# Gated cross-attention on one core: all transposes of batch 0 in one row, and two other reorderings

## The chip, the cores and the metric

The kernel runs on one core of one Trainium2 chip. The metric is the device time of one execution in microseconds. TensorE (PE) multiplies matrices and writes the PSUM banks; VectorE (DVE), ScalarE (ACT) and GpSimd (POOL) do the elementwise work; SyncE (SP) issues nearly all transfers.

## The reference

All data is float32, with B = 4 batches, N = 512 rows, M = 512 memory rows, D = 512 and a memory width of 256.

```python
memory_proj = jnp.einsum('bme,de->bmd', memory, W_mem)
scores = jnp.einsum('bnd,bmd->bnm', hidden_states, memory_proj) / jnp.sqrt(jnp.float32(D))
attn = jax.nn.softmax(scores, axis=-1)
memory_context = jnp.einsum('bnm,bmd->bnd', attn, memory_proj)
gate_input = jnp.concatenate([hidden_states, memory_context], axis=-1)
gate = jax.nn.sigmoid(jnp.einsum('bnf,df->bnd', gate_input, W_gate) + b_gate)
fused = hidden_states + gate * memory_context
return _rmsnorm(fused, norm_w)
```

## The kernel before

The kernel never forms `memory_proj`. With x for the hidden states and c for the memory it computes xW = x·W_mem, the scores (xW)·cᵀ, their softmax p, the small context ct = p·c, and from it both the context ct·W_memᵀ and the context's share of the gate, ct·(W_mem and the second half of W_gate multiplied once, `wgm`). The x share of the gate is x times the first half of W_gate.

Every float32 operand is split into a high part (`_hi`, ACT copies it into a shorter format) and a remainder (`_lo`, original minus high part, from DVE or POOL), and a product is three matmuls: hi·hi, hi·lo and lo·hi (the helper `product`, L530 to L534). Rows are cut in four tiles (n = 0 to 3) of 128. There are eight PSUM banks: `gate0` to `gate3` and `work0` to `work3`.

Each engine has its own instruction list, written out by hand, and they meet by semaphores. An engine runs its list strictly in order, so the order in the list decides what is held up by a wait.

On PE the list is: ten matmuls on zeros (L685), `first_products` (the xW product of batch 0 and the x share of gate tiles 0 and 1, in four k-steps as the weights arrive), `gate_weights` (wgm), the scores, `gate_x` for tiles 2 and 3, the transposes of p, and then `attend_ctx`, which forms ct. `attend_ctx(0)` waits until all four tiles of the transposed p are split, which is ACT (`pt_hi`, L446) and then DVE (`pt_lo`, L735 through `pt_remainder_from_bank`), tile by tile. A transposed tile takes four matmuls of 128x128 (L627). For batches 1 to 3 the transposed p comes another way (DVE blocks and a trip through memory), and PE has no transposes. From then on a loop over the batches runs the xW product and the scores of the next batch ahead of the gate and the context of this one.

In the first k-step DVE casts `wm_hi` itself (L739), then takes the remainders of x, of W_mem and of W_gate in that order. PE follows in the same order: W_hi·x_hi (L551), W_hi·x_lo (L556, behind `xt_ready`), W_lo·x_hi (L561, behind `wm_ready`), then the gate matmuls.

At the end of batch 3 (`last_epilogue`) a tile of output is: DVE adds the bias to the gate (`gate_sum`, L775), ACT takes tanh, DVE multiplies by the context (`gated_context`, L783), POOL adds x (`fuse`, L321; DVE does it for the last tile, L792), ACT squares and sums (L427), POOL adds epsilon (L326) and takes the power of minus one half (`root`, L330), and DVE scales the rows by it and by the norm weights (`scaled_rows`, L798). Tile 2 is treated another way: DVE multiplies its rows by the norm weights as soon as they are fused (L841), and ACT scales them later (L471). The last tile is worked in two halves of 256 columns.

Of the kernel before, what the change touches and what calls it, by code (L numbers as in the profile page):

```python
# [28 lines left out]
P = 128  # L29
# [3 lines left out]
def bass_gated_cross_attention(  # L33
# [15 lines left out]
    KD, KE, KM, TN = D // P, E // P, M // P, N // P  # L49
# [14 lines left out]
    with ExitStack() as stack:  # L64
        def sb(name, shape, dt=F32):
            return stack.enter_context(nc.sbuf_tensor(name, shape, dt))

        def sem(name):
            return stack.enter_context(nc.semaphore(name))

        def hi_lo(name, shape):
            return sb(name + "_hi", shape, F32R), sb(name + "_lo", shape, F32R)
# [5 lines left out]
        wm_raw = sb("wm_raw", [P, KD, E])  # L78
# [10 lines left out]
        xt_hi, xt_lo = hi_lo("xt", [P, 2, KD, N])  # L89
        ctxt_hi, ctxt_lo = hi_lo("ctxt", [P, KE, M])  # L90
        ctx_hi, ctx_lo = hi_lo("ctx", [P, KM, E])
        wm_hi, wm_lo = hi_lo("wm", [P, KD, E])
# [27 lines left out]
        xw_bank = [work[0], work[1]]  # L120
# [19 lines left out]
        wm0_hi_done = sem("wm0_hi_done")  # L140
        wm_hi_done = sem("wm_hi_done")
        wm_ready = sem("wm_ready")
# [386 lines left out]
        def _(pe):  # L529
# [11 lines left out]
            def first_products():  # L541

                for k in range(KD):
                    if k == 0:
                        pe.wait_ge(wm0_hi_done, 1)
                    else:
                        pe.wait_ge(wm_hi_done, k)
                    pe.wait_ge(xt_hi_done, k + 1)
                    for e in range(KE):
                        es = slice(e * P, (e + 1) * P)  # L550
                        nc.tensor.matmul(xw_bank[e][:, :], wm_hi[:, k, es], xt_hi[:, 0, k, :],  # L551
                                         start=k == 0, stop=False)
                    pe.wait_ge(xt_ready, k + 1)
                    for e in range(KE):
                        es = slice(e * P, (e + 1) * P)
                        nc.tensor.matmul(xw_bank[e][:, :], wm_hi[:, k, es], xt_lo[:, 0, k, :],  # L556
                                         start=False, stop=False)
                    pe.wait_ge(wm_ready, k + 1)
                    for e in range(KE):
                        es = slice(e * P, (e + 1) * P)  # L560
                        last = nc.tensor.matmul(xw_bank[e][:, :], wm_lo[:, k, es], xt_hi[:, 0, k, :],  # L561
                                                start=False, stop=k == KD - 1)
                        if k == KD - 1:
                            last.then_inc(xw_done, 1)
                    pe.wait_ge(wg1_hi_done, k + 1)
                    for n in range(2):
                        ns = slice(n * P, (n + 1) * P)
                        nc.tensor.matmul(gate[n][:, :], xt_hi[:, 0, k, ns], wg1_hi[:, k, :],  # L568
                                         start=k == 0, stop=False)
                    for n in range(2):  # L570
                        ns = slice(n * P, (n + 1) * P)
                        nc.tensor.matmul(gate[n][:, :], xt_lo[:, 0, k, ns], wg1_hi[:, k, :],  # L572
                                         start=False, stop=False)
                    pe.wait_ge(wg1_ready, k + 1)
                    for n in range(2):
                        ns = slice(n * P, (n + 1) * P)
                        nc.tensor.matmul(gate[n][:, :], xt_hi[:, 0, k, ns], wg1_lo[:, k, :],  # L577
                                         start=False, stop=False)
# [10 lines left out]
            def gate_x(b, n):  # L589
                ns = slice(n * P, (n + 1) * P)  # L590
                if b == 0:
                    pe.wait_ge(wgm_ready, n - 1)
                else:
                    pe.wait_ge(z_done, TN * (b - 1) + n + 1)
                for k in range(KD):
                    last = product(gate[n][:, :], xt_hi[:, b % 2, k, ns], xt_lo[:, b % 2, k, ns],
                                   wg1_hi[:, k, :], wg1_lo[:, k, :], k == 0, False)
                if n == TN - 1:
                    last.then_inc(xt_used, 1)
# [23 lines left out]
            def transposes(b, n):  # L623
                pe.wait_ge(prob_ready, TN * b + n + 1)
                for m in range(KM):
                    ms = slice(m * P, (m + 1) * P)
                    last = nc.tensor.transpose(tile_bank[n][:, ms], prob[:, n, ms], ident[:, :])  # L627
                last.then_inc(pt_done, 1)
# [60 lines left out]
            gate_weights(1)  # L689
            gate_x(0, 2)  # L690
            pe.wait_ge(ident_done, 1)
            transposes(0, 0)
            transposes(0, 1)
            gate_x(0, 3)
            transposes(0, 2)
            transposes(0, 3)
            attend_ctx(0)

            for b in range(B - 1):
# [17 lines left out]
            b = B - 1  # L717
# [14 lines left out]
        def _(dve):  # L732
            def remainder(lo, whole, hi, done):

                nc.vector.tensor_tensor(lo, whole, hi.bitcast(F32), ALU.subtract).then_inc(done, 1)  # L735
# [2 lines left out]
            dve.wait_ge(wm_loaded[0], 16)  # L738
            nc.vector.tensor_copy(wm_hi[:, 0, :], wm_raw[:, 0, :]).then_inc(wm0_hi_done, 1)  # L739
            for k in range(KD):  # L740
                dve.wait_ge(xt_hi_done, k + 1)
                remainder(xt_lo[:, 0, k, :], xt_raw[:, k, :], xt_hi[:, 0, k, :], xt_ready)
                if k == 0:
                    dve.wait_ge(wm0_hi_done, 1)
                else:
                    dve.wait_ge(wm_hi_done, k)
                remainder(wm_lo[:, k, :], wm_raw[:, k, :], wm_hi[:, k, :], wm_ready)
                dve.wait_ge(wg1_hi_done, k + 1)
                remainder(wg1_lo[:, k, :], wgt_raw[:, k, :], wg1_hi[:, k, :], wg1_ready)
            for k in range(KD):  # L750
                dve.wait_ge(wg2_hi_done, k + 1)
                remainder(wg2_lo[:, k, :], wgt_raw[:, KD + k, :], wg2_hi[:, k, :], wg2_ready)
# [17 lines left out]
            def gate_sum(b, i):  # L770
                n, cols = pieces(b)[i]
                dve.wait_ge(gate_done, TN * b + n + 1)
                if n >= 2:
                    dve.wait_ge(v_done, TN * b + n - 1)
                nc.vector.tensor_tensor(z[:, n % 2, cols], gate[n][:, cols], bias[:, cols], ALU.add)\  # L775
                    .then_inc(z_done, 1)
# [18 lines left out]
            def scaled_rows(b, i):  # L795
                n, cols = pieces(b)[i]
                dve.wait_ge(rstd_done, TN * b + n + 1)
                nc.vector.scalar_tensor_tensor(out=rows[:, n, cols], in0=rows[:, n, cols],  # L798
                                               scalar=rstd[:, n:n + 1], in1=normw[:, cols],
                                               op0=ALU.mult, op1=ALU.mult).then_inc(rows_done, 1)  # L800
# [30 lines left out]
            def last_epilogue(b):  # L831
                gate_sum(b, 0)
                gated_context(b, 0)
                gate_sum(b, 1)
                gated_context(b, 1)
                gate_sum(b, 2)
                gated_context(b, 2)
                scaled_rows(b, 0)
                scaled_rows(b, 1)
                dve.wait_ge(pool_fused_done, POOL_FUSED * (b + 1))  # L840
                nc.vector.tensor_tensor(z[:, 0, :], rows[:, 2, :], normw[:, :], ALU.mult).then_inc(weighted_done, 1)  # L841
                gate_sum(b, 3)
                gate_sum(b, 4)
                gated_context(b, 3)
                fuse(b, 3)
                gated_context(b, 4)
                fuse(b, 4)
                n = TN - 1
                dve.wait_ge(fused_done, DVE_FUSED * b + 2)
                nc.vector.tensor_tensor(z[:, 1, :], rows[:, n, :], normw[:, :], ALU.mult).then_inc(weighted_done, 1)  # L850
                dve.wait_ge(eps_done, TN * b + TN)
                dve.wait_ge(mean_done, TN * b + TN + 1)
                nc.vector.tensor_tensor(mean_eps[:, TN:TN + 1], mean_sq[:, TN:TN + 1], mean_eps[:, n:n + 1],  # L853
                                        ALU.add).then_inc(halves_done, 1)
                _, cols = LAST_PIECES[n]
                dve.wait_ge(weighted_done, 2)
                dve.wait_ge(rstd_done, TN * (b + 1))
                nc.vector.tensor_scalar(rows[:, n, cols], z[:, 1, cols], rstd[:, n:n + 1], None, ALU.mult)\
                    .then_inc(rows_done, 1)
# [94 lines left out]
```

## Time and profile before

| what | value |
|---|---|
| time, median of 3 runs | 176.02 us (175.88 to 176.27) |
| profiled execution, its own time | 176.14 us |
| its span in the trace | 174.0 us |
| PE busy | 164.8 us, 95% of the span |
| DVE, ACT, POOL busy | 97.5, 78.2, 71.1 us |
| DMA | 26.88 MB, mean 154 GB/s |

The profile describes one execution. The span runs from the first recorded instruction to the last; the time of the same execution is 2.14 us longer, which lies outside the span. Busy shares are averages over the whole span; what an engine waits for is read from the timeline of a short stretch. The records of an operation show its start and its own duration; consecutive operations of one engine overlap a little in these records.

### The profile page before, as it was taken

What the parts mean: (1) busy time and instruction counts of PE and PEld (TensorE: products, weight loads), DVE (VectorE), ACT (ScalarE), POOL (GpSimd) and SP (SyncE); (2) the same over time, 40 slices, a digit from 0 to 9 for tenths busy, and PEclk for the clock granted to TensorE, in tenths of its full rate; (3) what the DMA queues carried; (4) which work ended last, traced back from release to release, by engine and by line L of the source; (5) the groups of instructions that cost most, each with busy time, mean ns of one, the idle gap of its engine ahead of it and who ended that gap; (6) DMA issues with size and microseconds to landing.
All of it is one profiled execution on the core that took longest, in us unless ns stands there. A gap on an engine that the chain in (4) does not pass through costs nothing.

```text
span 174.0 us, 2085 instructions
## 1 busy us (share of the span) xinstructions
PE 164.8 (95%) x728; PEld 134.3 (77%) x728; DVE 97.5 (56%) x171; ACT 78.2 (45%) x165; POOL 71.1 (41%) x80
## 2 busy tenths in 40 slices
PE   7999999969999999999999999999999999999950
PEld 2688888848888888888888888888888888888840
DVE  0687475252259979303269969111389878026682
ACT  2568657373644259004742278014151473114542
POOL 1000912832980098901950298604100593002931
PEclk9999999999999999999999999999999999999995
DMA  3999768063126782473301864450003766510033
GB/s 108 295 369 410 294 230 347 0 241 121 28 98 241 192 265 90 178 229 137 112 8 34 221 227 158 125 205 0 0 0 98 164 226 241 184 57 0 6 129 112
DMA packets 12923, 26.88 MB, mean 154 GB/s; under 512 B 1264, under 2 KB 5104, under 8 KB 12528
## 3 DMA queue, kind: packets, MB, share of 16 engines
q1 hardware_dynamic: 12768, 26.61, 45.8%
q8 instruction: 6, 0.10, 0.3%
q10 hardware_dynamic: 144, 0.13, 0.2%
q14 instruction: 5, 0.04, 0.1%
HBM read 19.40 MB, written 7.34 MB: 154 GB/s over the span
## 4 chain that ended last, share of the span: by engine, by line
PE 90%; POOL 3%; DVE 2%; issue 2%; ACT 1%; POOLq 0%; DVEq 0%; ACTq 0%
PE work L532 15%; PE work L534 15%; PE work L533 15%; PE gate L532 12%; PE gate L534 12%; PE gate L533 12%; PE gate L685 3%; POOL rows L321 1%; PE work L551 1%; PE work L556 1%; PE gate L572 1%; PE gate L568 1%; PE work L561 1%; PE gate L577 1%; PE work L627 1%
## 5 line engine op out<-in xcount | busy, mean ns | idle before, releaser
L321 POOL TENSOR_TENSOR rows<-v,rows 128x512 f32<-128x512 f32 x12 | 15.5, 1295 | 47.5 <-DVE v L783 47.4
L735 DVE TENSOR_TENSOR ct_lo<-work,ct_hi 128x512 fp32r<-128x512 f32 x8 | 5.5, 692 | 29.8 <-ACT ct_hi L458 29.8
L532 PE MATMUL gate<-wg_hi,xt_hi 128*128 128x512 f32 x56 | 21.9, 391 | 0.0
L534 PE MATMUL gate<-wg_hi,xt_lo 128*128 128x512 f32 x56 | 21.8, 389 | 0.0
L533 PE MATMUL gate<-wg_lo,xt_hi 128*128 128x512 f32 x56 | 21.8, 389 | 0.0
L303 POOL TENSOR_TENSOR ctxt_lo<-ctxt_raw,ctxt_hi 128x512 fp32r<-128x512 f32 x8 | 13.6, 1721 | 20.0 <-ACT ctxt_hi L395 20.0
L458 ACT ACTIVATE ct_hi<-work 128x512 fp32r<-128x512 f32 x8 | 4.8, 598 | 32.4 <-PE work L534 32.4
L418 ACT ACTIVATE z<-z 128x512 f32<-128x512 f32 (+1 forms) x17 | 10.0, 601 | 20.0 <-DVE z L775 20.0
L303 POOL TENSOR_TENSOR ctx_lo<-ctx_raw,ctx_hi 128x512 fp32r<-128x512 f32 x8 | 10.2, 1291 | 20.0 <-ACT ctx_hi L404 20.0
L303 POOL TENSOR_TENSOR xt_lo<-xt_raw,xt_hi 128x512 fp32r<-128x512 f32 x12 | 15.1, 1298 | 7.0 <-ACT xt_hi L413 6.7
L441 ACT ACTIVATE prob<-work,neg_max 128x512 f32<-128x512 f32 x16 | 10.9, 688 | 12.7 <-DVE neg_max L760 12.7
L783 DVE SCALAR_TENSOR_TENSOR v<-z,work 128x512 f32<-128x512 f32 (+1 forms) x17 | 11.1, 655 | 6.3 <-ACT z L418 6.0
L427 ACT ACTIVATE v<-rows 128x512 f32<-128x512 f32 (+1 forms) x17 | 10.3, 605 | 9.4 <-POOL rows L321 8.7
L760 DVE TENSOR_REDUCE neg_max<-work 128x1 f32<-128x512 f32 x16 | 11.0, 692 | 5.9 <-PE work L534 5.6
L532 PE MATMUL work<-pt_hi,ctx_hi 128*128 128x512 f32 x32 | 12.5, 392 | 1.7 <-DVE pt_lo L735 1.7
L330 POOL TENSOR_TENSOR rstd<-mean_eps,minus_half 128x1 f32<-128x1 f32 x16 | 12.5, 779 | 2.0 <-DVE mean_eps L853 0.8
L804 DVE SCALAR_TENSOR_TENSOR xw_lo<-work,xw_hi 128x512 fp32r<-128x512 f32 x8 | 5.4, 690 | 13.2 <-ACT xw_hi L436 13.2
L533 PE MATMUL work<-wmt_lo,ct_hi 128*128 128x512 f32 (+1 forms) x34 | 12.8, 377 | 0.0
L534 PE MATMUL work<-wmt_hi,ct_lo 128*128 128x512 f32 (+1 forms) x34 | 12.8, 376 | 0.0
L532 PE MATMUL work<-wmt_hi,ct_hi 128*128 128x512 f32 (+1 forms) x34 | 12.8, 376 | 0.0
L532 PE MATMUL work<-ctxt_hi,xw_hi 128*128 128x512 f32 x32 | 12.4, 389 | 0.0
L533 PE MATMUL work<-ctxt_lo,xw_hi 128*128 128x512 f32 x32 | 12.4, 389 | 0.0
(95 smaller groups left out, 391.7 us busy)
## 6 DMA issues: line engine op xcount, KB each, us to landing
rows<-x_dram SPq DMA_DIRECT2D x4, 1024.0 KB, 6.0
out_dram<-rows SPq DMA_DIRECT2D x15, 256.0 KB, 2.1
xt_raw<-x_t_dram SPq DMA_DIRECT2D x3, 1024.0 KB, 4.7
blocks<-raw_then_blocks SPq DMA_DIRECT2D x24, 128.0 KB, 2.3
raw_then_blocks<-blocks SPq DMA_DIRECT2D x6, 512.0 KB, 4.1
ctxt_raw<-ctx_t_dram SPq DMA_DIRECT2D x4, 512.0 KB, 3.9
ctx_raw<-ctx_dram SPq DMA_DIRECT2D x4, 512.0 KB, 5.8
xt_raw<-x_t_dram SPq DMA_DIRECT2D x4, 256.0 KB, 5.3
```

The lines of the kernel that those rows point to most:

```text
L303: nc.gpsimd.tensor_tensor(lo, raw, hi.bitcast(F32), ALU.subtract).then_inc(ready, slices)
L321: nc.gpsimd.tensor_tensor(rows[:, n, cols], v[:, n % 2, cols], rows[:, n, cols], ALU.add)\
L330: nc.gpsimd.tensor_tensor(rstd[:, n:n + 1], mean_eps[:, i:i + 1], minus_half[:, :], ALU.pow).then_inc(rstd_done, 1)
L418: nc.scalar.activation(z[:, n % 2, cols], z[:, n % 2, cols], ACT.Tanh, scale=0.5)\
L427: nc.scalar.activation(v[:, n % 2, cols], rows[:, n, cols], ACT.Square, scale=SCALE, accum_out=mean_sq[:, i:i + 1]).then_inc(mean_done, 1)
L441: nc.scalar.activation(prob[:, n, :], tile_bank[n][:, :], ACT.Exp, bias=neg_max[:, n:n + 1], accum_out=row_sum[:, n:n + 1]).then_inc(exp_d ...
L532: nc.tensor.matmul(bank, w_hi, m_hi, start=start, stop=False)
L533: nc.tensor.matmul(bank, w_hi, m_lo, start=False, stop=False)
L534: return nc.tensor.matmul(bank, w_lo, m_hi, start=False, stop=stop)
L735: nc.vector.tensor_tensor(lo, whole, hi.bitcast(F32), ALU.subtract).then_inc(done, 1)
L760: nc.vector.tensor_reduce(neg_max[:, n:n + 1], tile_bank[n][:, :], AX.X, ALU.max, negate=True)\
L783: nc.vector.scalar_tensor_tensor(out=v[:, n % 2, cols], in0=z[:, n % 2, cols], scalar=1.0, in1=(last_context_bank if b == B - 1 else conte ...
```

## The change

Three lists are reordered; no instruction is added or removed.

1. In the first k-step DVE takes the remainder of W_mem ahead of that of x. In all four k-steps PE does the W_lo·x_hi matmuls ahead of W_hi·x_lo, with the two waits exchanged.
2. On PE all sixteen transposes of batch 0 come ahead of `gate_x(0, 3)`; before, eight came ahead and eight behind it.
3. In the last epilogue DVE multiplies tile 2 by the norm weights (L841) ahead of `scaled_rows` of tile 1.

```diff
+                    pe.wait_ge(wm_ready, k + 1)
+                    for e in range(KE):
+                        es = slice(e * P, (e + 1) * P)
+                        nc.tensor.matmul(xw_bank[e][:, :], wm_lo[:, k, es], xt_hi[:, 0, k, :],
+                                         start=False, stop=False)
                     pe.wait_ge(xt_ready, k + 1)
                     for e in range(KE):
                         es = slice(e * P, (e + 1) * P)
-                        nc.tensor.matmul(xw_bank[e][:, :], wm_hi[:, k, es], xt_lo[:, 0, k, :],
-                                         start=False, stop=False)
-                    pe.wait_ge(wm_ready, k + 1)
-                    for e in range(KE):
-                        es = slice(e * P, (e + 1) * P)
-                        last = nc.tensor.matmul(xw_bank[e][:, :], wm_lo[:, k, es], xt_hi[:, 0, k, :],
+                        last = nc.tensor.matmul(xw_bank[e][:, :], wm_hi[:, k, es], xt_lo[:, 0, k, :],
                                                 start=False, stop=k == KD - 1)
...
             pe.wait_ge(ident_done, 1)
-            transposes(0, 0)
-            transposes(0, 1)
+            for n in range(TN):
+                transposes(0, n)
             gate_x(0, 3)
-            transposes(0, 2)
-            transposes(0, 3)
             attend_ctx(0)
...
             for k in range(KD):
+                if k == 0:
+                    dve.wait_ge(wm0_hi_done, 1)
+                    remainder(wm_lo[:, k, :], wm_raw[:, k, :], wm_hi[:, k, :], wm_ready)
                 dve.wait_ge(xt_hi_done, k + 1)
                 remainder(xt_lo[:, 0, k, :], xt_raw[:, k, :], xt_hi[:, 0, k, :], xt_ready)
-                if k == 0:
-                    dve.wait_ge(wm0_hi_done, 1)
-                else:
+                if k > 0:
                     dve.wait_ge(wm_hi_done, k)
-                remainder(wm_lo[:, k, :], wm_raw[:, k, :], wm_hi[:, k, :], wm_ready)
+                    remainder(wm_lo[:, k, :], wm_raw[:, k, :], wm_hi[:, k, :], wm_ready)
...
                 scaled_rows(b, 0)
-                scaled_rows(b, 1)
                 dve.wait_ge(pool_fused_done, POOL_FUSED * (b + 1))
                 nc.vector.tensor_tensor(z[:, 0, :], rows[:, 2, :], normw[:, :], ALU.mult).then_inc(weighted_done, 1)
+                scaled_rows(b, 1)
                 gate_sum(b, 3)
```

## Rows read from the trace of the kernel before

**Rows 1.** The page: the chain of work that ended last, by engine

```profile
PE 90%; POOL 3%; DVE 2%; issue 2%; ACT 1%; POOLq 0%; DVEq 0%; ACTq 0%
```

**Rows 2.** Busy time in one stretch: length, PE busy (instructions), granted clock, DMA share, GB/s

```profile
36.90:160.00 123.10, 123.10 (x544) 1.00 0.42 134
```

**Rows 3.** Timeline of the first k-step: start us, duration us, engine, line, operation

```profile
5.06 0.29 DVE L739 CAST wm_hi<-wm_raw 128x256 fp32r<-128x256 f32 x1 [3.93 <-DMA wm_raw<-w_mem_dram]
5.41 0.69 DVE L735 TENSOR_TENSOR xt_lo<-xt_raw,xt_hi 128x512 fp32r<-128x512 f32 x1
...
5.53 1.07 PE L551 MATMUL work<-xt_hi,wm_hi 128*128 128x512 f32 x2
...
6.02 0.42 DVE L735 TENSOR_TENSOR wm_lo<-wm_raw,wm_hi 128x256 fp32r<-128x256 f32 x1
6.16 0.47 PEld L556 LDWEIGHTS work<-xt_lo,wm_hi 128*128 128x128 f32 x2 [0.16 <-DVE xt_lo L735]
```

**Rows 4.** Timeline, hand-over into the second k-step

```profile
7.81 0.40 ACT L383 ACTIVATE wm_hi<-wm_raw 128x256 fp32r<-128x256 f32 x1
...
8.52 0.41 PEld L551 LDWEIGHTS work<-xt_hi,wm_hi 128*128 128x128 f32 x2
```

**Rows 5.** Timeline of batch 0, from the last softmax tile to the first ct matmul

```profile
27.25 0.49 DVE L767 TENSOR_SCALAR prob<-prob,inv_sum 128x512 f32<-128x512 f32 x1
...
30.51 1.03 PE L627 MATMUL work<-ident,prob 128*128 128x128 f32 x8
31.14 1.09 ACT L446 ACTIVATE pt_hi<-work 128x512 fp32r<-128x512 f32 x2 [0.48 <-PE work L627]
...
31.77 1.29 DVE L735 TENSOR_TENSOR pt_lo<-work,pt_hi 128x512 fp32r<-128x512 f32 x2 [2.47 <-ACT pt_hi L446]
...
35.39 1.29 DVE L735 TENSOR_TENSOR pt_lo<-work,pt_hi 128x512 fp32r<-128x512 f32 x2 [2.33 <-ACT pt_hi L446]
...
36.82 0.47 PE L532 MATMUL work<-pt_hi,ctx_hi 128*128 128x512 f32 x1 [1.67 <-DVE pt_lo L735]
```

**Rows 6.** The chain in order of time, same stretch: start, share of the chain, work

```profile
30.67 0.87 PE work L627 x8
...
34.28 0.45 PE work L627 x4
...
36.82 0.47 PE work L532
```

**Rows 7.** Timeline of the last epilogue

```profile
163.15 1.77 DVE L798 SCALAR_TENSOR_TENSOR rows<-rows,rstd,normw 128x512 f32<-128x512 f32 x1 [0.16 <-POOL rstd L330]
...
164.33 0.64 POOL L326 TENSOR_TENSOR mean_eps<-mean_sq,eps 128x1 f32<-128x1 f32 x1
...
165.05 0.55 POOL L330 TENSOR_TENSOR rstd<-mean_eps,minus_half 128x1 f32<-128x1 f32 x1
...
165.63 0.75 DVE L798 SCALAR_TENSOR_TENSOR rows<-rows,rstd,normw 128x512 f32<-128x512 f32 x1 [0.71 <-POOL rstd L330]
...
165.84 0.96 POOL L330 TENSOR_TENSOR rstd<-mean_eps,minus_half 128x1 f32<-128x1 f32 x1
165.88 0.39 PE L534 MATMUL gate<-wgm_hi,ct_lo 128*128 128x512 f32 x1
...
166.30 0.68 DVE L841 TENSOR_TENSOR z<-rows,normw 128x512 f32<-128x512 f32 x1
...
166.91 0.75 DVE L775 TENSOR_TENSOR z<-gate,bias 128x256 f32<-128x256 f32 x2
```

**Rows 8.** Timeline of DVE and POOL in the epilogue of batch 0

```profile
66.11 0.75 DVE L798 SCALAR_TENSOR_TENSOR rows<-rows,rstd,normw 128x512 f32<-128x512 f32 x1
66.58 0.33 POOL L326 TENSOR_TENSOR mean_eps<-mean_sq,eps 128x1 f32<-128x1 f32 x1
66.78 1.29 DVE L735 TENSOR_TENSOR pt_lo<-raw_then_blocks,pt_hi 128x512 fp32r<-128x512 f32 x2
66.98 0.88 POOL L330 TENSOR_TENSOR rstd<-mean_eps,minus_half 128x1 f32<-128x1 f32 x1
```

## The prediction

> **What bounds the kernel now.** I read the chain of work that ended last first. PE makes up 90% of it [rows 1]: the kernel lasts as long as PE's list, plus what stands ahead of it and behind it. Next come the busy times by stretch: from 36.90 to 160.00 us PE has no idle time at all, at a granted clock of 1.00 [rows 2]. A reorder on another engine is worth nothing in there. Three places are left, and the change has one part in each: the first k-step, the one hole in PE's work (1.67 us ahead of the first ct matmul, ended by DVE's `pt_lo` [rows 5]), and the tail behind PE's last matmuls, where DVE, POOL and ACT hand each other one tile at a time [rows 7]. I read those three as timelines. Since PE is solid after the hole, everything that follows hangs on PE and moves with it; a gain at the hole reaches the end whole, unless a transfer or POOL's work sits at a fixed time, which is weighed below.
>
> **Part 1, the first k-step.** PE's weight load for W_hi·x_lo (L556) starts at 6.16 us, after an idle 0.16 us, released by `xt_lo`, which DVE ended at 5.41 + 0.69 = 6.10 [rows 3]. With `wm_lo` first, DVE can start it as soon as its cast has ended at 5.35 and ends about 5.39 + 0.42 = 5.81, so the load of L561 needn't wait any more. `xt_lo` then ends at about 6.42 to 6.50. PE asks for it two matmuls later. Twelve matmuls of this size take 2.74 us further on (part 2), so two take 0.46; the load stood at 6.16, 6.0 without the idle, and now comes at about 6.0 + 0.46 = 6.46: just about met. The gain is at most the idle 0.16 us and at least nothing. It may be nothing because the two L551 matmuls take 1.07 us together and the second may itself be what the next one waits for, load or no load. I take the middle, 0.08 us. It is kept if later hand-overs have room. The tightest that I found is the second k-step: `wm_hi` is ready at 7.81 + 0.40 = 8.21 and PE's load starts at 8.52 [rows 4], 0.31 us of room. In k-steps 1 to 3 DVE's order stays, and PE now asks for `wm_lo`, the later remainder, two matmuls (0.46 us) sooner. That costs nothing as long as PE runs behind DVE there; the load in rows 4 has no idle time ahead of it.
>
> **Part 2, the transposes.** Before, by the ends in the chain: the first eight transposes end at 30.67 + 0.87 = 31.54; `gate_x(0, 3)` (twelve matmuls) ends at 34.28, so it takes 2.74; eight more transposes take another 0.87 and end at 35.15; then PE waits, and the first ct matmul ends at 36.82 + 0.47 = 37.29 [rows 6]. After: sixteen transposes end at 30.67 + 2 x 0.87 = 32.41, `gate_x(0, 3)` at 35.15, and the first ct matmul, now at the pace of its neighbours (0.23), at 35.38. PE does the same work, and the hole goes: 37.29 - 35.38 = 1.91 us.
>
> This holds if the four tiles of p are split in time. The softmax is no limit: the last tile of `prob` is ready at 27.25 + 0.49 = 27.74, ahead of the first transpose at 30.51 [rows 5]. ACT splits two tiles in 1.09 us from 31.14, DVE two in 1.29 from 31.77 [rows 5]. Four in a row end at 31.14 + 2.18 = 33.32 on ACT and 31.77 + 2.58 = 34.35 on DVE. Before, the first ct matmul ended 37.29 - (35.39 + 1.29) = 0.61 us after the last `pt_lo`. That would now allow it at 34.96, against the 35.38 that PE reaches by its own list: 0.42 us of cover. So the split lies under `gate_x(0, 3)`, which is the work that hides it. If DVE were late by more than 0.42 us, only the surplus comes off the gain. Behind `pt_hi` and `pt_lo`, ACT and DVE split `wmt` and ACT the next `ctxt`; those come earlier too. The transfers for batch 1 don't depend on the moved instructions: they are released by POOL's `xt_lo` and by the loads before. Nothing is late next, by these rows.
>
> **Part 3, the tail.** Before: `scaled_rows` of tile 0 ends at 163.15 + 1.77 = 164.92, DVE idles 0.71 us for the root of tile 1 (165.05 + 0.55 = 165.60), scales tile 1 from 165.63 to 166.38, weighs tile 2 (L841, 0.68) until 166.98, and only then adds the bias for the last tile (L775 at 166.91 in the records), although PE had that gate tile ready at 165.88 + 0.39 = 166.27 [rows 7]. If L841 fitted wholly into the idle 0.71 us, L775 would start 0.6 us sooner (0.68 less the records' overlap), and all that follows with it: tanh, v, the fuse, the squares, the last root and the store.
>
> But POOL's root lies beside it. Whenever a small POOL operation meets a DVE operation with two inputs from SBUF, it is long: L326 takes 0.64 us against `scaled_rows` of tile 0, and the root 0.96 us against that of tile 1, where an undisturbed root takes 0.55 [rows 7]. The nearest pattern to the new order is in batch 0's epilogue: L798, at once another two-input operation (L735), and POOL's L326 and L330 beside them. There L326 slips in between the two (it ends at 66.91, 0.05 after L798's end), and the root is held and ends at 66.98 + 0.88 = 67.86, which is 1.00 us after L798's end at 66.86 [rows 8]. In the new order L798 of tile 0 ends at 164.92, L841 follows at once, and by that row the root of tile 1 ends at 164.92 + 1.00 = 165.92, 0.32 later than now. Tile 1 is scaled from 165.95 to 166.70, and L775 can start at 166.63 instead of 166.91: 0.28 us gained. Bounds: 0 (the root waits for L841 and then takes its 0.55: 164.85 + 0.68 + 0.08 + 0.55 = 166.16, and with L326 held as well, 166.2, where scaling tile 1 ends at 166.98 as before) and 0.6. I take 0.28, since its row is the same pattern. The other small root, of tile 2, slips from 166.80 to about 167.1; ACT needs it only after the second tanh half, near 167.8, so it costs nothing.
>
> The Trainium skill (SBUF — State Buffer, "Who interferes with whom") says that a VectorE instruction with two SBUF inputs contends with a GpSimd instruction that reads SBUF, and that whoever issues first holds the shared pair for its whole instruction while the other fully blocks. Taken to the letter, with L841 issued straight after L798 ahead of the waiting L326, the sum of this part would be 0 instead of 0.28; the 66.91 of rows 8 speaks for the slip in between.
>
> **Sum.** 0.08 + 1.91 + 0.28 = 2.27 us off the profiled execution's own 176.14 (span 174.0), so 173.87; that execution is 0.12 above the median of the runs shown, 176.02, which gives 173.75, or 173.8.
>
> **Rivals.**
> - *DVE never gets ahead in the tail* (POOL's L326 stays behind L841): the idle moves from ahead of tile 1 to POOL and part 3 is worth 0. For it: every POOL operation beside a two-input one is longer. Against: rows 8. Time 176.02 - 1.99 = 174.0. Chance 14%.
> - *The tail gains all of it*: the root isn't held. Time 176.02 - 0.08 - 1.91 - 0.6 = 173.4. Against: four long roots or L326 in rows 7 and 8. Chance 10%.
> - *The hole doesn't go, it shrinks*: the split of p is the limit and not PE, for instance because ACT, DVE and PE meet in the PSUM banks when all four tiles are in flight. If each of the four `pt_lo` takes 0.9 us instead of 0.65, the last is 1.0 us later, 0.6 past the cover: part 2 is worth 1.3 us and the time is 174.4. Nothing in rows 5 shows such a slowdown with two tiles in flight. This is also how the change might not do what it says. Chance 9%.
> - *Slower*: the clock. A matmul of 512 columns takes 2.74 / 12 = 0.23 us [rows 6], which is the 2.4 GHz level; at the other level, 1.2 GHz, 512 columns take 0.43. If the chip took the clock down after a row of sixteen short transposes, each of the matmuls behind it would cost 0.2 us more, and after 2.27 / 0.2, some 11 of them, the gain is gone; 36 of them, up to the end of `attend_ctx`, would put the time near 176.02 - 2.27 + 7.2 = 181. Against: eight in a row, and then a hole, left the next matmuls at 0.23 and the granted clock at 1.00 [rows 2, 6]. Chance 2%.
>
> The forecast (all three parts near the values above) has 65%.
>
> **How the numbers follow.** The likeliest case gives 173.75 with its own range of 173.5 to 174.0 (part 1 from 0 to 0.16, part 3 within 0.15). The tail rivals add 173.4 below and 174.0 above, and the shrunken hole 174.4. Leaving out a little on each side and allowing 0.2 us for the times' own spread (175.88 to 176.27), the range is 173.2 to 174.4. Within 0.2% (about what a measurement of this kernel can tell from no change) is 175.67 to 176.37. Only a hole that stays nearly whole or a loss elsewhere would lead there: 2%. Faster 96%, slower 2%.
>
> **What would show it.** In the changed profile: sixteen L627 in one row; the four `pt_lo` back to back, the last ending some 0.5 us or more before `gate_x(0, 3)` ends; no wait of PE for `pt_lo`; PE's last matmul 2.0 us earlier. In the tail: L841 directly behind the first L798, the root of tile 1 about 0.9 us long, L775 0.3 us sooner relative to PE's last gate matmul. A root of 0.55 beside L841 means the second rival, an L326 that ends after L841 the first. A `pt_lo` of more than 0.8 us each is the third. The prediction is wrong if PE waits anew behind `gate_x(0, 3)`, or if a stretch later in the trace, solid now, shows a hole, which would mean something at a fixed time that I took to move with PE.

## The result and the profile after

| | before | changed |
|---|---|---|
| median of 4 runs | 176.13 us (175.88 to 176.27) | 173.97 us (173.62 to 174.01) |
| span of the profiled execution | 174.0 us | 171.9 us |
| its own time | 176.14 us | 174.01 us |

The ratio is 0.9875 with a 95% interval of 0.9856 to 0.9893: 1.25% faster, about 2.2 us. The forecast was 173.8 us, in a range of 173.2 to 174.4.

First the page of the changed kernel, its busy time by engine. PE's busy time is where it was (164.8 before); the span around it is shorter, so the share rises.

```profile
PE 164.6 (96%) x728; PEld 134.3 (78%) x728; DVE 97.3 (57%) x171; ACT 78.2 (45%) x165; POOL 71.6 (42%) x80
```

The timeline of the changed kernel, the stretch of [rows 5]:

```profile
30.52 1.91 PE L627 MATMUL work<-ident,prob 128*128 128x128 f32 x16
...
31.79 2.48 DVE L733 TENSOR_TENSOR pt_lo<-work,pt_hi 128x512 fp32r<-128x512 f32 x4 [2.47 <-ACT pt_hi L446]
...
35.04 0.39 PE L532 MATMUL work<-pt_hi,ctx_hi 128*128 128x512 f32 x1
```

Sixteen transposes stand in one row, ACT (2.07 us from 31.16) and DVE split four tiles without a pause, and the first ct matmul has no idle time ahead of it, where [rows 5] show 1.67 us. Its chain, as in [rows 6] (start, share of the chain, work):

```profile
30.69 1.75 PE work L627 x16
...
35.20 0.23 PE work L532
```

The first ct matmul ends at 35.20 + 0.23 = 35.43 instead of 37.29: 1.86 us sooner, though the transposes start no sooner (chain 30.69, before 30.67). The stretch up to the tail is solid, as in [rows 2] (length, PE busy, granted clock, DMA share, GB/s):

```profile
34.80:160.00 125.20, 125.20 (x554) 1.00 0.42 135
```

Nothing of the gain is lost on the way to the tail: PE's last gate matmul starts at 164.01 instead of 165.88, 1.87 us sooner. The tail, as in [rows 7]:

```profile
161.26 1.78 DVE L798 SCALAR_TENSOR_TENSOR rows<-rows,rstd,normw 128x512 f32<-128x512 f32 x1
...
162.44 0.64 POOL L326 TENSOR_TENSOR mean_eps<-mean_sq,eps 128x1 f32<-128x1 f32 x1
...
162.95 0.68 DVE L840 TENSOR_TENSOR z<-rows,normw 128x512 f32<-128x512 f32 x1
...
163.16 0.88 POOL L330 TENSOR_TENSOR rstd<-mean_eps,minus_half 128x1 f32<-128x1 f32 x1
...
164.01 0.39 PE L534 MATMUL gate<-wgm_hi,ct_lo 128*128 128x512 f32 x1
...
164.07 0.75 DVE L798 SCALAR_TENSOR_TENSOR rows<-rows,rstd,normw 128x512 f32<-128x512 f32 x1 [0.44 <-POOL rstd L330]
...
164.74 0.75 DVE L775 TENSOR_TENSOR z<-gate,bias 128x256 f32<-128x256 f32 x2
```

The root of tile 1 takes 0.88 us beside DVE's multiply (L841 before, L840 now) where it took 0.55. It ends 1.00 us after the first L798 (161.26 + 1.78 = 163.04; 163.16 + 0.88 = 164.04). The bias of the last tile (L775) starts 0.73 us after PE's last gate matmul; before it was 166.91 - 165.88 = 1.03. That is 0.30 us.

### The profile page after: what moved, and what is told of

It is laid out like the page before. It is cut to its first block, busy times and chain, and to the rows that moved or that the text cites. A ratio compares the mean times of both kernels' runs of the same rounds, so it can differ in the third digit from the quotient of the medians.

```text
span 171.9 us, 2085 instructions
## 1 busy us (share of the span) xinstructions
PE 164.6 (96%) x728; PEld 134.3 (78%) x728; DVE 97.3 (57%) x171; ACT 78.2 (45%) x165; POOL 71.6 (42%) x80
## 4 chain that ended last, share of the span: by engine, by line
PE 91%; POOL 3%; DVE 1%; issue 1%; ACT 1%; POOLq 0%; DVEq 0%; ACTq 0%
PE work L534 15%; PE work L532 15%; PE work L533 15%; PE gate L534 12%; PE gate L532 12%; PE gate L533 12%; PE gate L685 3%; POOL rows L321 1%; PE work L551 1%; PE gate L568 1%; PE work L556 1%; PE gate L572 1%; PE gate L577 1%; PE work L561 1%; PE work L627 1%
## 5 line engine op out<-in xcount | busy, mean ns | idle before, releaser
L534 PE MATMUL work<-ctxt_hi,xw_lo 128*128 128x512 f32 x32 | 12.4, 389 | 0.0
```

Source lines behind the costliest of these rows:

```text
L534: return nc.tensor.matmul(bank, w_lo, m_hi, start=False, stop=stop)
```

## The experiments

Each kernel was compared with the kernel before on its own chip; the ratio is to that one.

### Each part alone

The edits are the parts of the diff shown above, one at a time.

> Only the first part: DVE takes the remainder of W_mem first in k-step 0 and PE follows that order; the transposes and the tail as before. Theory of the prediction: 0.0 to 0.16 us faster than before (ratio 0.999 to 1.000), the two L551 matmuls and their successor closer together by about 0.1 us. Rival (the later k-steps hang on arriving transfers and ACT's copies, so what k-step 0 gains is given back): the ends of the last first-product matmul stay where they were, ratio 1.000 within 0.0005, and the trace shows a wait of PE for a high part of W_gate in k-step 0.

Measured: 176.02 against 176.04 us, ratio 0.9998 (0.9989 to 1.0006). Nothing.

> Only the second part: sixteen transposes in one row ahead of the x gate of tile 3. Theory: the hole of 1.67 us ahead of the first ct matmul goes, 1.9 us faster (176.1 to 174.2, ratio 0.989). Rival (parts of the gain belong to the other two edits): 1.5 us or less here.

Measured: 174.08 against 176.04 us, ratio 0.9886 (0.9873 to 0.9900), 1.96 us. The transposes are nearly all of the gain.

> Only the third part: in the last epilogue tile 2 is multiplied by the norm weights ahead of scaling tile 1. Theory: the root of tile 1 is held by that multiply and takes about 0.9 us, the bias of the last tile starts 0.3 us sooner, 0.3 us faster (ratio 0.998). Rival (the multiply hides wholly in DVE's idle time): root 0.55 us, 0.6 us faster (ratio 0.9965). Other rival: nothing gained, ratio 1.000.

Measured: 175.76 against 176.04 us, ratio 0.9983 (0.9974 to 0.9992), 0.28 us. The timeline of its tail shows the held root by itself: DVE's multiply lasts 0.68 us from 164.78, and the root beside it 0.88 us from 164.98.

> The changed kernel without its first part (k-step 0 as before; transposes in one row and the new tail order kept). Theory: the first part is worth nothing, so this is as fast as the whole change, 173.8 to 174.0 us, ratio 0.987 to 0.988. Rival (the first part is worth its 0.08 to 0.16 us when the others are in): 174.1 us, ratio 0.9885.

Measured: 173.81 against 176.08 us, ratio 0.9868 (0.9849 to 0.9888), which is the whole change's 0.9875 within its interval. The whole change was also run again beside a later set:

> The whole change once more, on the chip of the runs beside it, to compare them with. Every theory expects 173.9 us, ratio 0.9875.

Measured: 173.88 against 176.03 us, ratio 0.9874 (0.9862 to 0.9887).

By medians the parts add up: 0.02 + 1.96 + 0.28 = 2.26 us, and the whole is 2.15 to 2.16.

### How much cover the gate matmuls give

Here the row of transposes is put in the middle of the x gate of tile 3; `gate_x` is told which k-steps to do (its changed head is left out of the cut below).

```diff
-            for n in range(TN):
-                transposes(0, n)
-            gate_x(0, 3)
+            gate_x(0, 3, range(2))
+            for n in range(TN):
+                transposes(0, n)
+            gate_x(0, 3, range(2, KD))
```

> The changed kernel, with the row of sixteen transposes put behind the first six of the twelve matmuls of the x gate of tile 3, so that only six matmuls lie between the transposes and the ct matmuls. Theory (the split of p by ACT and DVE takes about 3.6 us from the first transpose to the first ct matmul and the gate matmuls only cover it): in the changed kernel the last pt_lo ends at 34.27 and would allow a ct matmul to end at 34.88 where PE ended one at 35.43, so 0.55 us of cover; taking six matmuls (1.37 us) of cover away opens a hole of about 0.8 us, 0.8 us slower than the changed kernel, 174.8 us, ratio to the kernel before 0.992. Rival (what helped is that the transposes stand in one row, whatever lies behind them): no hole, 174.0 us.

Measured: 174.87 against 176.04 us, ratio 0.9938 (0.9924 to 0.9952), 0.9 to 1.0 us slower than the whole change in either of its sets. Its timeline shows the hole back, though the sixteen transposes still stand in one row:

```profile
32.76 2.48 DVE L734 TENSOR_TENSOR pt_lo<-work,pt_hi 128x512 fp32r<-128x512 f32 x4 [3.83 <-ACT pt_hi L446]
...
35.39 0.47 PE L532 MATMUL work<-pt_hi,ctx_hi 128*128 128x512 f32 x1 [0.60 <-DVE pt_lo L734]
```

PE idles 0.60 us and the first matmul behind the hole takes 0.24 more than its neighbours, 0.84 us together. That is what six matmuls of cover less should cost by the changed kernel's rows (0.55 us to spare, 1.37 taken). So the row of sixteen is not enough by itself: what helps is how many matmuls stand behind it.

### What holds the root

ACT copies the norm weights into a PSUM bank that the last batch no longer needs, and DVE's multiply of tile 2 takes them from there.

```diff
             def last_epilogue(b):
                 tanh(b, 0)
+                act.wait_ge(normw_loaded, 16)
+                nc.scalar.activation(gate[0][:, :], normw[:, :], ACT.Copy).then_inc(normw_copied, 1)
...
                 dve.wait_ge(pool_fused_done, POOL_FUSED * (b + 1))
-                nc.vector.tensor_tensor(z[:, 0, :], rows[:, 2, :], normw[:, :], ALU.mult).then_inc(weighted_done, 1)
+                dve.wait_ge(normw_copied, 1)
+                nc.vector.tensor_tensor(z[:, 0, :], rows[:, 2, :], gate[0][:, :], ALU.mult).then_inc(weighted_done, 1)
```

> The changed kernel, with ACT copying the norm weights into the PSUM bank gate0 after tanh of tile 0 of the last batch, and only DVE's multiply of tile 2 taking them from there, so that this multiply reads one operand from SBUF instead of two. Theory (a DVE operation with two inputs from SBUF holds POOL's root): the root of tile 1 takes 0.55 us instead of 0.88 although the multiply lies beside it, the bias of the last tile starts 0.3 us sooner, 0.3 us faster than the changed kernel, 173.7 us, ratio to the kernel before 0.9863. Rival (POOL's root is slow beside any DVE multiply, wherever its inputs are): root 0.88 us, 174.0 us, ratio 0.988.

Measured: 173.40 against 176.08 us, ratio 0.9844 (0.9827 to 0.9861). Its timeline (the lines of this kernel lie a little further down):

```profile
162.87 0.68 DVE L844 TENSOR_TENSOR z<-rows,gate 128x512 f32<-128x512 f32 x1
...
163.08 0.55 POOL L331 TENSOR_TENSOR rstd<-mean_eps,minus_half 128x1 f32<-128x1 f32 x1
...
163.87 0.96 POOL L331 TENSOR_TENSOR rstd<-mean_eps,minus_half 128x1 f32<-128x1 f32 x1
...
164.35 0.76 DVE L778 TENSOR_TENSOR z<-gate,bias 128x256 f32<-128x256 f32 x2
```

L778 starts 164.35 - 163.93 = 0.42 us after PE's last gate matmul (163.93 in this trace) instead of 0.73, 0.31 us sooner, as expected. The median is some 0.5 us below the whole change's, more than the tail explains, and the spans tell where the rest lies. They are 171.3 to 171.5 us here and 171.5 to 171.9 for the changed kernel, some 0.35 us apart, which is the tail; the part of the time that lies outside the span is 1.93 to 1.97 us here against 2.07 to 2.20 in the runs of the changed kernel. These nearly 0.2 us don't come from the tail; what shortens that part isn't shown. The same multiply, 0.68 us long and at the same place beside the root, leaves the root at 0.55 us once one of its inputs is in PSUM. The next root, beside a scaling that still has two SBUF inputs (L801, 0.75 us from 163.66), takes 0.96 in the same trace.

In the next kernel the scaling of tiles 0 and 1 reads the norm weights from PSUM too, and DVE's wait for the copy moves ahead of the scaling of tile 0.

```diff
-                                               scalar=rstd[:, n:n + 1], in1=normw[:, cols],
+                                               scalar=rstd[:, n:n + 1], in1=(gate[0] if b == B - 1 else normw)[:, cols],
...
+                dve.wait_ge(normw_copied, 1)
                 scaled_rows(b, 0)
```

> As psum_weigh_only, and the scaling of tiles 0 and 1 of the last batch takes the norm weights from PSUM too. Theory: the scaling of tile 0, 1.77 us beside POOL's fuse, takes 0.7 us; the small POOL operations beside all three take 0.2 and 0.55 us; but the bias of the last tile then waits for PE's gate matmul, which ends 0.4 us after it is started, so it starts at most 0.3 us sooner than in the changed kernel: 173.7 us, the same as psum_weigh_only. Rival: no operation gets shorter, 174.0 us.

Measured: 173.42 against 176.08 us, ratio 0.9849 (0.9829 to 0.9870), the same as the one before it. The operations got shorter as the theory says, the scaling of tile 0 from 1.77 to 0.75 us and the second root from 0.96 to 0.55:

```profile
161.58 0.75 DVE L801 SCALAR_TENSOR_TENSOR rows<-rows,rstd,gate 128x512 f32<-128x512 f32 x1 [0.24 <-POOL rstd L331]
...
163.83 0.55 POOL L331 TENSOR_TENSOR rstd<-mean_eps,minus_half 128x1 f32<-128x1 f32 x1
...
164.66 0.76 DVE L778 TENSOR_TENSOR z<-gate,bias 128x256 f32<-128x256 f32 x2 [0.37 <-PE gate L537]
```

But L778 now waits 0.37 us for PE. It starts 0.42 us after PE's last gate matmul (164.24 in this trace), just as in psum_weigh_only. The tail behind it hangs on PE's last gate matmul, and a faster DVE has nothing more to give there.

### Why the first part gives nothing

The timeline of p1_kstep_only:

```profile
5.46 0.70 PE L551 MATMUL work<-xt_hi,wm_hi 128*128 128x512 f32 x2
...
6.34 0.63 ACT L385 ACTIVATE wg_hi<-raw_then_blocks 128x512 fp32r<-128x512 f32 x1 [1.03 <-DMA raw_then_blocks<-w_gate_t_dram]
6.39 0.30 PEld L561 LDWEIGHTS work<-xt_lo,wm_hi 128*128 128x128 f32 x2 [0.21 <-DVE xt_lo L735]
...
7.03 0.30 PEld L568 LDWEIGHTS gate<-wg_hi,xt_hi 128*128 128x128 f32 x2 [0.34 <-ACT wg_hi L385]
```

The wait for `xt_lo` hasn't gone, it has moved behind the two W_lo matmuls (0.21 us), and behind it comes a new one of 0.34 us, for ACT's copy of W_gate, whose transfer landed at 6.34. To take that second wait away, ACT's own queue issued the first slice of W_gate:

```diff
+            act.dma_start(wgt_raw[:, 0, :], w_gate_t[:, 0, :]).then_inc(wg1_loaded[0], 16)
             for k in range(KD):
...
-                sp.dma_start(wgt_raw[:, k, :], w_gate_t[:, k, :]).then_inc(wg1_loaded[k], 16)
+                if k > 0:
+                    sp.dma_start(wgt_raw[:, k, :], w_gate_t[:, k, :]).then_inc(wg1_loaded[k], 16)
```

> The whole change, and the first slice of W_gate (k = 0) is issued by ACT's queue at the start instead of as the third transfer of SP's queue, so that it lands earlier. Theory (the first part gains 0.15 to 0.2 us up to PE's L561 and loses it where PE then waits for ACT's copy of that slice): PE has no wait at L568 in k-step 0, the gate-weight product starts 11.0 us after the first L551 matmul, and this is 0.15 us faster than actq_old_kstep. Rival (the first part gains nothing in any case): both take the same within 0.05 us.

Measured: 174.71 us (174.18 to 175.94), ratio 0.9927 (0.9899 to 0.9955).

> As actq_new_kstep, but with k-step 0 in its order of before (remainder of x first). Theory: the copy of W_gate comes early too, but PE waited for the remainder of x and not for W_gate, so nothing is gained against the change without its first part: the gate-weight product starts 11.2 us or more after the first L551 matmul, time 173.9 us. Rival: the same as actq_new_kstep.

Measured: 174.68 us (174.11 to 176.31), ratio 0.9946 (0.9916 to 0.9976).

> actq_new_kstep with the norm weights of DVE's multiply of tile 2 in PSUM (as in psum_weigh_only). If both effects are real and independent: 0.3 us faster than actq_new_kstep and 0.3 to 0.45 us faster than the whole change, 173.5 us. If the gain of psum_weigh_only was the spread between runs: the same as actq_new_kstep.

Measured: 174.01 us (173.57 to 175.78), ratio 0.9906 (0.9872 to 0.9939).

All three missed, and in the same way: they are slower than the same kernels without the ACT queue, and scatter by 1.8 to 2.2 us where the others scatter by 0.2 to 0.8. The times of each fall in two groups with nothing between them: 174.11 to 174.68 and 175.86 to 176.31 us for actq_old_kstep, 174.18 to 174.92 and one of 175.94 for actq_new_kstep, 173.57 to 174.21 and 175.58 to 175.78 for psum_weigh_actq.

Part of the loss is common to both groups. DVE could cast the slice of W_mem, on which the very first product waits, at 6.47 us in actq_new_kstep, 5.80 in actq_old_kstep and 6.22 in psum_weigh_actq, instead of at 4.97 in the changed kernel. The first three transfers are now issued at 0.74, 0.74 and 1.18 us, where the changed kernel has 0.74, 1.18 and 1.64; that they get in each other's way is likely and not shown. PE idled for 0.9 to 1.5 us behind its matmuls on zeros.

The gap between the groups is TensorE's clock, as far as the one profile of a longer execution shows it. That is the profile of psum_weigh_actq (175.58 us):

```profile
6.57 1.22 PE L556 MATMUL work<-xt_hi,wm_hi 128*128 128x512 f32 x2 [0.94 <-DVE wm_hi L742]
7.59 1.06 PE L561 MATMUL work<-xt_hi,wm_lo 128*128 128x512 f32 x2
8.44 1.06 PE L566 MATMUL work<-xt_lo,wm_hi 128*128 128x512 f32 x2
```

Two matmuls of 512 columns take 0.85 us here (7.59 to 8.44), 0.43 each, the 1.2 GHz level, and it stays so for the first seven. In the other two profiled executions, both of the shorter group, they follow each other by 0.23 us where PE doesn't wait, from the first product on, the 2.4 GHz level. There PE's ten matmuls on zeros took 3.84 and 4.11 us, the last of them already at the higher level; here all ten were at the lower one (4.45 us), and then PE idled 0.94 us. From the first product to the first matmul of the gate weights it is 12.56 us here and 11.15 in the other two, 1.41 us more, most of the distance between the groups. The profile gives 1.00 as the mean granted clock of this stretch all the same, so the level is read from the spacing of the matmuls.

For the question that they were made for, the two profiled executions of actq_new_kstep and actq_old_kstep still say something: in neither does PE wait for the copy of W_gate, both run at the higher level, and both take 11.15 us from the first product to the gate weights. Expected were 11.0 and 11.2 or more. PE waits 0.30 us for `xt_lo` in both, only at another place. That speaks for the rival, that the first part gains nothing, with one execution of each. The psum kernel stays 0.7 us ahead of actq_new_kstep by medians, and in the shorter groups too, but with this scatter that is no sharp measurement.

The last run put the pieces together that had shown something:

> psum_weigh_only without the first part of the change (k-step 0 as before the change; transposes in one row; new tail order; the norm weights of DVE's multiply of tile 2 in PSUM). Theory (the first part is worth nothing that can be measured, the PSUM operand 0.3 to 0.5 us): 173.4 us, ratio 0.9845, the root of tile 1 at 0.55 us again. Rival (psum_weigh_only was fast because of its first k-step): 173.8 us, ratio 0.987.

Measured: 173.15 against 176.10 us, ratio 0.9833 (0.9815 to 0.9850). It is the fastest kernel of this study: transposes in one row, new tail order, one operand in PSUM, and k-step 0 left as it was. Its interval overlaps that of psum_weigh_only, so it doesn't show that the old k-step 0 is better.

## Why the prediction was right, point by point

**Part 2** was forecast at 1.91 us; the trace shows 1.86 and the run of it alone 1.96. The cover was forecast at 0.42 us and measures 0.55: the last `pt_lo` ends at 31.79 + 2.48 = 34.27 (forecast 34.35), would allow a ct matmul to end 0.61 later, at 34.88, and PE ended it at 35.43. mid_transposes_after_six showed what lies beyond the cover. The rival in which the four split tiles slow each other has no support: four took 2.48 us, 0.62 each, a little less than two had by themselves. Nor did the clock fall; the gate matmuls behind the sixteen transposes run at 0.23 us each, the 2.4 GHz level.

**Part 3** was forecast at 0.28 us, from the pattern of [rows 8]; the trace shows 0.30, the run alone 0.28. L326 slips in between the two DVE operations (162.44 + 0.64 = 163.08, 0.04 after L798's end) and the root ends 1.00 us after L798, both as in [rows 8]. The Trainium skill's rule (SBUF — State Buffer, "Who interferes with whom"), that a VectorE instruction with two SBUF inputs contends with a GpSimd instruction that reads SBUF, is borne out: an input in PSUM brings the root from 0.88 to 0.55. What the strict reading would have cost, L326 kept out between two DVE instructions issued back to back, did not happen in the traces that I read.

**Part 1** was forecast at 0.08 us within 0 to 0.16; it measures 0.02, with an interval from 0.1 us slower to 0.2 us faster, so the term was too large by less than can be told. Two steps of its working were off. The first is the later hand-over. I took the room in the second k-step (0.31 us) for the tightest and passed over W_gate's copy in the first: it was ready at 6.34 in the profile before, where PE came 0.8 us later, but in the traces of this study without the ACT queue that copy starts anywhere from 5.59 to 6.52, and in the changed kernel's PE waited 0.26 us for it.

The second is the pace of PE. I reckoned k-step 0 at 0.23 us a matmul. In the profile before, the first L551 matmul takes 0.77 us and the pair 1.07; in p1_kstep_only it takes 0.47 and the pair 0.70. The longer ones are still at the lower level of the clock, at which the matmuls on zeros run (0.43 us apart), and beside them the wait of the weight load costs PE little: from the first L551 matmul to the first of the next product it is 0.90 us in the profile before, with the wait, and 0.86 in the changed kernel, without it. From the first L551 matmul to the first matmul of the gate weights it is 11.19 to 11.37 us in the five traces with the old order (before, p2, p3, p23, psum_weigh_old_kstep) and 11.02 to 11.63 in the six with the new one (changed, again, p1, mid, and the two psum kernels), and it goes mostly with the length of the first pair, 0.70 to 1.22 us. The pair is short in three of the five and in two of the six, and its first matmul shows it already (0.47 or 0.48 us against 0.76 to 0.79), before the two orders differ on PE. The one trace with the new order, a short pair and W_gate at 5.84 (mid) has the shortest, 11.02, but the two ACT queue kernels, with short pairs and no wait for W_gate, show 11.15 in both orders. So a gain of up to 0.15 us in some executions is possible and not shown.

**The sum** was 2.27 us and came out at 2.13 between the two profiled executions: part 2 short by 0.05, part 1 by 0.1. The latter is less than the 0.18 us by which that first stretch differs among the traces with the old order, so how near part 1 came in this pair of traces is luck. The prediction's list of signs has PE's last matmul 2.0 us earlier; its last gate matmul came 1.87 us earlier. The rest of the assumption, that everything behind the hole moves with PE, held to 0.01 us over 130 us (1.86 us at the first ct matmul, 1.87 at the last gate matmul).

## What to carry to other kernels

Where PE waits for a chain on other engines, ask what independent matmuls are left and put them behind the start of that chain, not around it: the gain is the hole, up to the length of the work moved, and the trace of before gives it to 0.1 us. Work that is moved into another engine's idle time isn't free where the two hold each other up: look for the same pair of neighbours elsewhere in the trace and read what the pair costs. Where two inputs from SBUF are what collides, a copy of one of them in an idle PSUM bank removes the collision for the price of one copy on an idle engine. Where an edit is worth a tenth of a microsecond at the start of a kernel, read in several traces first at which level of the clock PE runs there.

## What the runs showed of the hardware

- A POOL operation of 128x1 beside a DVE operation with two SBUF inputs doesn't go on until that one ends: roots took 0.88 and 0.96 us instead of 0.55 (the one of 0.88 ended 0.41 us behind DVE's multiply), additions 0.64 instead of 0.19 (ending 0.04 us behind DVE's scaling). With one of DVE's inputs in PSUM they took 0.55 and 0.19. It works the other way too: the scaling of tile 0 took 1.77 us beside POOL's fuse and 0.75 once its norm weights came from PSUM.
- Sixteen float32 transposes of 128x128 in one row take 1.75 us on PE, 0.11 each.
- Moving the third of the first transfers to a second queue made the slice of W_mem, the second, usable 0.8 to 1.5 us later than in the changed kernel, and the kernel's times fall in two groups up to 2.2 us apart at their ends.
- In the one traced execution of a longer group, PE ran ten matmuls on zeros at the 1.2 GHz level, idled 0.94 us, and ran the next seven at that level too (0.43 us each instead of 0.23). In the two traces where the clock had risen before such an idle time (1.12 and 1.52 us), the matmuls behind it ran at 0.23.
